# Attention groups of the first 1024 rows issued one pair of heads ahead, softmax factors on ScalarE and GpSimd, second residual sum on TensorE

## The edit

- The order of groups becomes 0, 1, 2, 3 of the first pair, then by turns a long group of pair p and a short group of pair p + 1, and at the end the long groups 5, 4, 7, 6 of the last pair alone. The feed-forward takes the groups as 0, 1, 2, 3, 4, 5, 6, 7.
- For this, the lower halves of keys and values and all projection weights get two buffers each. Room comes from fewer `turned` buffers (7 for 9) and from tighter rows of probabilities. Projections of the next pair are no longer bound to the last reader of the whole pair but to that of their own half.
- The softmax factors exp(lowest - chunk maximum) come from four small ScalarE activations with a bias, in place of a VectorE subtraction and one activation. The product with the row sums and the final scales go from VectorE to GpSimd.
- The second residual sum is an identity matmul into the bank of the down projection; the layer norm reads that bank in PSUM, which is held until ScalarE has applied the norm. VectorE's sum is gone.
- The scheduler's weights and some estimated durations are others.

```diff
--- before.py
+++ after.py
@@ -25,7 +25,7 @@
 GQ = GT * P
 BANK = 512
 RING = 7
-UNITS = 9
+UNITS = 7
 FF = 352
 BLK = 16
 FFK = [(0, 128), (128, 128), (256, 96)]
...
@@ -39,12 +39,16 @@
 
 
 
-
-ORDERS_OF_PAIRS = [[0, 1, 4, 5, 2, 3, 6, 7]] + [[4, 0, 5, 1, 6, 2, 7, 3]] * (PAIRS - 2) + [[4, 0, 5, 1, 6, 2, 7, 3]]
-LAST_ORDER = ORDERS_OF_PAIRS[LAST]
-SEQUENCE = [(p, g) for p in range(PAIRS) for g in ORDERS_OF_PAIRS[p]]
+SHORT, LONG, LAST_LONG = [0, 1, 2, 3], [4, 5, 6, 7], [5, 4, 7, 6]
+SEQUENCE = [(0, g) for g in SHORT]
+for _p in range(LAST):
+    for _pair in zip(LONG, SHORT):
+        SEQUENCE += [(_p, _pair[0]), (_p + 1, _pair[1])]
+SEQUENCE += [(LAST, g) for g in LAST_LONG]
+LAST_ORDER = SHORT + LAST_LONG
+
+FF_BUFFER = [0, 0, 0, 1, 0, 1, 0, 1]
 PLACE = {pg: n for n, pg in enumerate(SEQUENCE)}
-PROJECTIONS = [("q", 0), ("k", 0), ("q", 1), ("k", 1)]
 MAX_RUN = 1
 
 BOTH_HEADS = (LAST,)
...
@@ -102,14 +106,23 @@
 
 
 CHANGE = {"PE": 140, "ACT": 1300}
-HOLD = {"PE": 50, "ACT": 0}
-
...
+def hidden_free(x):
+
+    used = [y for y in range(x) if FF_BUFFER[y] == FF_BUFFER[x]]
+    if used:
+        return [("turn1", used[-1], 1)]
+    return [("P", LAST, "q", 1), ("P", LAST, "k", 1), ("V", LAST, 1)] if FF_BUFFER[x] == 1 else []
 
 
 def feed_forward_steps(steps):
...
@@ -134,7 +147,7 @@
         steps[("turn0", x)] = Step(pe, 300, [("fin0", x)] + old("up", 2, 1), 0, (("tc0", x),), "full")
         steps[("tc0", x)] = Step(a, 380, [("turn0", x)], 1)
         for t in range(GT):
-            steps[("up", x, t)] = Step(pe, 1250, [("tc0", x)] + old("turn1", 2, 1) + ([("up", x, 0)] if t else []),
+            steps[("up", x, t)] = Step(pe, 1250, [("tc0", x)] + ([("up", x, 0)] if t else []) + hidden_free(x),
                                        0, (("silu", x, t), ("prod", x, t)), "full")
             steps[("silu", x, t)] = Step(a, 460, [("up", x, t)], 0, mode="silu")
             steps[("prod", x, t)] = Step(v, 520, [("silu", x, t)] + ([("prod", x, 0)] if t else []), 0)
...
@@ -148,12 +161,11 @@
             last = ("q1", x, s)
         steps[("fin1", x)] = Step(pl, 1450, [last], 0)
         for t in range(GT):
-            steps[("turn1", x, t)] = Step(pe, 400, [("fin1", x)] + old("down", 2) + ([("turn1", x, 0)] if t else []),
+            steps[("turn1", x, t)] = Step(pe, 400, [("fin1", x)] + old("down", 2 - t) + ([("turn1", x, 0)] if t else []),
                                           0, (("tc1", x, t),), "full")
             steps[("tc1", x, t)] = Step(a, 640, [("turn1", x, t)], 1)
-        steps[("down", x)] = Step(pe, 700, [("tc1", x, 0), ("tc1", x, 1)], 0, (("sum", x),), "full")
-        steps[("sum", x)] = Step(v, 420, [("down", x)] + old("ln1b", 2), 0)
-        steps[("ln1a", x)] = Step(v, 950, [("sum", x)], 5)
+        steps[("down", x)] = Step(pe, 1150, [("tc1", x, 0), ("tc1", x, 1)], 0, (("ln1b", x),), "full")
+        steps[("ln1a", x)] = Step(v, 980, [("down", x)], 5)
         steps[("rs1", x)] = Step(pl, 1300, [("ln1a", x)], 0)
         steps[("ln1b", x)] = Step(a, 900, [("rs1", x)], 3)
 
...
-        for w, s in PROJECTIONS:
-            after = [last_s] if p > 0 else list(both("xcopy" if w == "q" else "lcopy", s))
-            steps[("P", p, w, s)] = Step(("PE",), 1716, after + follow(last_p), 2, both("pcopy", p, w, s), "column")
-            for h in range(2):
-                steps[("pcopy", p, w, s, h)] = Step(either, copy_of(BANK), [("P", p, w, s)], 2)
-            last_p = ("P", p, w, s)
         for s in range(2):
-            after = follow(last_m) if p > 0 else list(both("lcopy", s))
-            steps[("V", p, s)] = Step(("PE",), 1716, after + ([("V", p, 0)] if s else []), 1, both("vcopy", p, s),
-                                      "column")
+
+            ahead = (p - 1, p - 2) if s == 0 else (p - 1, p - 1)
+            for w, q in zip("qk", ahead):
+                if p == 0:
+                    after = list(both("xcopy" if w == "q" else "lcopy", s))
+                else:
+                    readers = SHORT if (w, s) == ("q", 0) else last_long(q)
+                    after = [last_scores(q, readers[-1])] if q >= 0 else []
+                steps[("P", p, w, s)] = Step(("PE",), 1716, after + follow(last_p), 2, both("pcopy", p, w, s), "column")
+                for h in range(2):
+                    steps[("pcopy", p, w, s, h)] = Step(either, copy_of(BANK), [("P", p, w, s)], 2)
+                last_p = ("P", p, w, s)
+            if p == 0:
+                after = list(both("lcopy", s))
+            else:
+                q = ahead[1]
+                after = [("M", q, last_long(q)[-1], units_of(last_long(q)[-1])[-1])] if q >= 0 else []
...
@@ -409,12 +440,14 @@
         x_lat = sb("x_lat", [C, 2 * T])
         xT, latT = x_lat[:, 0:T], x_lat[:, T:2 * T]
         qT = sb("qT", [P, T])
-        kT = sb("kT", [P, T])
-        v = sb("v", [P, NT, P])
-        WIDTH = {0: 768, 1: 1024, 4: 1792, 5: 2048}
-        probs_of = {g: sb(f"probs{g}", [P, GT, 2, w]) for g, w in WIDTH.items()}
-        for g in (2, 3, 6, 7):
-            probs_of[g] = probs_of[g - 2]
+        k_low = [sb(f"k_low{k}", [P, T // 2]) for k in range(2)]
+        k_high = sb("k_high", [P, T // 2])
+        v_low = [sb(f"v_low{k}", [P, NT // 2, P]) for k in range(2)]
+        v_high = sb("v_high", [P, NT // 2, P])
+
+
+        longest = [2, 3, 6, 7]
+        probs = [sb(f"probs{k}", [P, sum(2 * (GT * g + t + 1) * P for t in range(GT))]) for k, g in enumerate(longest)]
         turned = [sb(f"turned{k}", [P, 4 * GQ]) for k in range(UNITS)]
...
+        def probs_of(g, t, h, a, m, rows=slice(0, P)):
+
+            tiles_of = [GT * longest[BUFFER[g]] + k + 1 for k in range(GT)]
+            at = (2 * sum(tiles_of[:t]) + h * tiles_of[t]) * P + a
+            return probs[BUFFER[g]][rows, at:at + m]
+
+        def keys(p, rows, a, m):
+            half = T // 2
+            return k_low[p % 2][rows, a:a + m] if a < half else k_high[rows, a - half:a - half + m]
+
+        def values_of(p, j, n=1):
+
+            half = NT // 2
...
 
         @block.sync
         def _(sp):
             def load_qk(p):
-                sp.dma_start(w_qp[:, :], w_q[:, bass.ds(p * P, P)]).then_inc(wqk_loaded, 16)
-                sp.dma_start(w_kp[:, :], w_kv_up[:, bass.ds(p * P, P)]).then_inc(wqk_loaded, 16)
+                sp.dma_start(w_qp[p % 2][:, :], w_q[:, bass.ds(p * P, P)]).then_inc(wqk_loaded[p % 2], 16)
+                sp.dma_start(w_kp[p % 2][:, :], w_kv_up[:, bass.ds(p * P, P)]).then_inc(wqk_loaded[p % 2], 16)
 
             def load_v(p):
...
+                wait_filled(sp, ("P", p - 2, "k", 1))
+                load_qk(p)
+                wait_filled(sp, ("V", p - 2, 1))
                 load_v(p)
-                if p < LAST:
-                    wait_filled(sp, ("P", p) + PROJECTIONS[-1])
-                    load_qk(p + 1)
-                wait_filled(sp, ("O", p - 1, ORDERS_OF_PAIRS[p - 1][-1]))
+                wait_filled(sp, ("O", p - 2, LONG[-1]))
                 load_o(p)
             for x, g in enumerate(LAST_ORDER):
-                sp.wait_ge(normed[1], x + 1)
+                wait_read(sp, ("down", x))
...
@@ -632,14 +685,32 @@
             pool.affine_select(out=full, in_=full, compare_op=ALU.is_ge, fill=MASKED, base=HEAD - 2,
                                pattern=[[0, HEAD]], channel_multiplier=-1).then_inc(consts_made, 1)
 
+            def products(p, g):
+                nc_ = n_chunks(g)
+                last = [i for i in ORDERS["ACT"] if i[:3] == ("exp", p, g)][-1]
+                wait_read(pool, ("S",) + last[1:5], last[5])
+                pool.wait_ge(factor_ready, count(("X", p, g)))
+                pool.tensor_tensor(rowsum[:, g, :, :, 0:nc_], factor[:, g, :, :, 0:nc_], rowsum[:, g, :, :, 0:nc_],
+                                   ALU.mult).then_inc(product_ready, 1)
+
+            def row_scales(p, g):
+                nc_ = n_chunks(g)
+                pool.wait_ge(inverse_ready, count(("N", p, g)))
+                pool.tensor_tensor(scales[:, g, :, :, 0:nc_], factor[:, g, :, :, 0:nc_],
+                                   inverse[:, g, :, :].unsqueeze(3).to_broadcast([P, GT, 2, nc_]),
+                                   ALU.mult).then_inc(scales_ready, 1)
+
             def scale_rows(p, g, c):
-                pool.wait_ge(scales_ready, count(("scales", p, g)))
+                if n_chunks(g) > 1:
+                    pool.wait_ge(scales_ready, count(("C", p, g)))
+                else:
+                    pool.wait_ge(inverse_ready, count(("N", p, g)))
                 for t in range(GT):
                     a, m = chunk(GT * g + t, c)
                     for h in range(2):
-                        row = probs_of[g][:, t, h, a:a + m]
-                        pool.tensor_scalar(row, row, scales[:, g, t, h, c:c + 1], 1.0, ALU.mult,
-                                           ALU.mult).then_inc(rows_scaled, 1)
...
```

(150 more changed lines are left out.)

165 lines of the change are left out of this document (73 added, 92 removed), and 3 rows, old and new, of the table LEAN.

## The program it belongs to

```python
def _L0_attn_ref(x, w_kv_down, w_kv_up, w_q, w_out):        # x: (1, 2048, 128)
    latent_kv = x @ w_kv_down                                # rank 128
    kv = latent_kv @ w_kv_up
    k, v = (kv[..., :HD], kv[..., HD:])                      # 16 heads x 64
    ...
    att = jnp.einsum('bqhd,bkhd->bhqk', q, k) * scale
    att = jnp.where(causal, att, -jnp.inf)
    att = jax.nn.softmax(att, axis=-1)
    y = jnp.einsum('bhqk,bkhd->bqhd', att, v)
    return y.reshape(Bx, Tx, HD) @ w_out

def _L0_ffn_ref(x, w_gate, w_up, w_down):                    # 352 hidden
    gate = fp4_linear(x, w_gate)       # both operands: blocks of 16, max/6 as scale, rounded to the E2M1 grid
    y = fp4_linear(x, w_up)
    h = jax.nn.silu(gate) * y
    return fp4_linear(h, w_down)

x = _layernorm(x + attn(x)); x = _layernorm(x + ffn(x))
```

## Baseline

| | |
|---|---|
| time, median of 3 runs | 914.88 us (914.08 to 920.76) |
| the profiled execution's own time | 917.56 us |
| its span in the profile | 915.8 us |
| TensorE (PE) busy | 858.4 us, 94% |
| TensorE weight loads (PEld) busy | 555.5 us, 61% |
| VectorE (DVE) busy | 702.3 us, 77% |
| ScalarE (ACT) busy | 668.9 us, 73% |
| GpSimd (POOL) busy | 434.5 us, 47% |
| TensorE share of the chain that ended last | 84% |
| mean granted TensorE clock | 0.978 |

### Profiler output for the unedited kernel

The page is one execution under the profiler, slowest core; times in us unless marked ns, Lnnn a source line. Parts: engine busy times, 40 slices in busy tenths (PEclk is TensorE's granted clock), DMA queues, the critical chain, the costliest instruction groups (busy, mean ns, idle before and its releaser), DMA issues.

```text
span 915.8 us, 25066 instructions
## 1 busy us (share of the span) xinstructions
PE 858.4 (94%) x9993; PEld 555.5 (61%) x9993; DVE 702.3 (77%) x1484; ACT 668.9 (73%) x1911; POOL 434.5 (47%) x720
## 2 busy tenths in 40 slices
PE   7899999989999999999998999989998999998964
PEld 3455666546755666557754766547754766566643
DVE  3898676987699776977598767977588676998884
ACT  3987687857698777887695777857596776996633
POOL 0164834663405941663448440743447441539633
PEclk9999999999999999999999999999999999998976
DMA  3000000000000000000000000000000000000000
GB/s 86 8 5 2 8 2 8 2 8 1 8 2 1 8 3 7 2 7 3 7 1 1 8 2 7 2 8 1 8 1 2 3 1 4 2 2 7 14 1 29
DMA packets 10114, 6.45 MB, mean 7 GB/s; under 512 B 784, under 2 KB 10000, under 8 KB 10000
## 3 DMA queue, kind: packets, MB, share of 16 engines
q1 hardware_dynamic: 10000, 4.85, 1.9%
HBM read 3.75 MB, written 1.05 MB: 5 GB/s over the span
## 4 chain that ended last, share of the span: by engine, by line
PE 84%; DVE 4%; POOL 4%; ACT 4%; issue 3%; DMA 1%; SPq 0%; ACTq 0%; POOLq 0%; DVEq 0%
PE ring L980 27%; PE y_ps L1023 25%; PE ring L1005 15%; PE ring L950 7%; PE ring L1037 3%; PE ring L962 3%; POOL probs L641 3%; ACT probs L709 2%; PE ring L1118 1%; PE ring L1100 1%; DVE negmax L797 1%; DMA resid<-in_L_attn_x_dram 1%; PE ring L988 1%; POOL rstd L646 1%; POOL x_lat L657 1%
## 5 line engine op out<-in xcount | busy, mean ns | idle before, releaser
L641 POOL TENSOR_SCALAR probs<-probs,scales 128x512 f32<-128x512 f32 (+3 forms) x640 | 393.2, 638 | 381.8 <-DVE scales L827 350.9
L709 ACT ACTIVATE probs<-ring,negmax 128x512 f32<-128x512 f32 (+3 forms) x640 | 389.1, 636 | 43.3 <-DVE negmax L797 37.1
L797 DVE TENSOR_REDUCE negmax<-ring 128x1 f32<-128x512 f32 (+3 forms) x576 | 309.0, 602 | 29.8 <-PE ring L980 24.1
L980 PE MATMUL ring<-kT,qT 64*128 64x512 f32 (+3 forms) x1280 | 283.2, 555 | 5.4 <-ACT probs L709 4.0
L1023 PE MATMUL y_ps<-turned,v 128*64 128x256 f32 (+1 forms) x2304 | 257.4, 370 | 0.0
L1023 PEld LDWEIGHTS y_ps<-turned,v 128*64 128x64 f32 x2304 | 158.1, 137 | 76.0 <-issue 5.3
L980 PEld LDWEIGHTS ring<-kT,qT 64*128 64x128 f32 x1280 | 113.6, 186 | 118.1 <-issue 89.8
L785 DVE COPY turned<-ring 128x512 f32<-128x512 f32 (+1 forms) x228 | 139.7, 661 | 58.8 <-PE ring L1005 56.7
L683 ACT COPY turned<-ring 128x512 f32<-128x512 f32 (+1 forms) x348 | 170.9, 579 | 11.5 <-PE ring L1005 10.8
L1005 PE MATMUL ring<-ident,probs 64*128 64x64 f32 x4352 | 160.1, 226 | 9.9 <-issue 5.0
L1005 PEld LDWEIGHTS ring<-ident,probs 64*128 64x128 f32 x4352 | 147.7, 140 | 26.5 <-issue 20.4
(11 more groups left out here) (94 smaller groups left out, 559.5 us busy)
## 6 DMA issues: line engine op xcount, KB each, us to landing
resid<-in_L_attn_x_dram SPq DMA_DIRECT2D x2, 512.0 KB, 4.7
out_dram<-ffn SPq DMA_DIRECT2D x8, 128.0 KB, 1.8
w_qp<-in_L_attn_w_q_dram SPq DMA_DIRECT2D x8, 64.0 KB, 1.9
w_kp<-in_L_attn_w_kv_up_dram SPq DMA_DIRECT2D x8, 64.0 KB, 2.1
w_vp<-in_L_attn_w_kv_up_dram SPq DMA_DIRECT2D x8, 64.0 KB, 1.9
w_op<-in_L_attn_w_out_dram SPq DMA_DIRECT2D x8, 64.0 KB, 1.9
ffn<-in_L_ffn_w_down_dram SPq DMA_DIRECT2D x1, 176.0 KB, 2.8
ffn<-in_L_ffn_w_gate_dram SPq DMA_DIRECT2D x1, 128.0 KB, 3.2
```

Of the source, the lines that this page charges most:

```text
L641: pool.tensor_scalar(row, row, scales[:, g, t, h, c:c + 1], 1.0, ALU.mult, ALU.mult).then_inc(rows_scaled, 1)
L709: act.activation(probs_of[g][:, t, h, a:a + m], banks[bank_of(use, h)][:, 0:m], ACT.Exp, bias=negmax[:, g, t, h, c:c + 1], scale=1.0, accu ...
L797: ins = dve.tensor_reduce(negmax[:, g, t, h, c:c + 1], banks[bank_of(use, h)][:, 0:m], AX.X, ALU.max, negate=True)
L980: ins = pe.matmul(into[h][:, 0:m], qT[rows, i * P:(i + 1) * P], kT[rows, a:a + m], start=True, stop=not end)
```

## Measured

The kernel now needs 1.6% less time.

| | before | changed |
|---|---|---|
| time, median | 915.57 us (4 runs) | 900.58 us (4 runs, 900.34 to 900.86) |
| ratio | | 0.9837, 95% interval 0.9802 to 0.9871 |
| span of the profiled execution | 915.8 us | 898.5 us |
| TensorE busy | 858.4 us | 856.8 us |
| TensorE idle (span less busy) | 57.4 us | 41.7 us |

The account below looks back on a forecast made before the run. TensorE was taken to bound the kernel nearly everywhere, its 57.4 us of idle time being what could be won. Stall 5, clock 3 and projections 3, less 4 of costs, gave 7 us: 908 us, range 896 to 920 us.

Parts of the forecast that it names:

- Where TensorE has no gaps, taking the subtraction from VectorE buys nothing: Nearly everywhere in the kernel TensorE is busy, so removing VectorE's 35.9 us of subtraction was to gain nothing there.
- The freer projections return 3 us in the middle: Middle of the kernel: of some 20 us of TensorE idle time, less bound projections may return 3 us.
- The end stays, a serial chain that the last group must go through: Last 48 us from a group's norm at 867.8 us: small serial steps, TensorE mostly idle, unchanged in both kernels.
- The stall and the lower clock of 820 to 860 us should go, about 8 us: At 820 to 860 us, earlier feed-forwards were to remove the stall, about 5 us, and the lower clock, 3 us.
- Sixteen identity matmuls cost about 2 us: Down projections: sixteen added identity matmuls were to cost about 2 us, as twelve matmuls there take 1.55 us.
- seven buffers and a held bank: Two fewer turned buffers and a longer held bank, with the identity matmuls, were to cost perhaps 4 us in all.
- The way to the other side: TensorE waits for banks during early feed-forwards, ScalarE and VectorE loaded unevenly at the end: 10 us more, 925 us; slower 0.15.

## Looking back

### Why the prediction was right in its range and too low in its gain

The prediction was 908 us with a range of 896 to 920 us; 900.58 us were measured. It had the direction right, and TensorE as the engine that bounds the kernel; its gain of 7 us was half of the measured 15 us. That the number fell into a range of 24 us owes something to luck: the two parts that make up the gain, four stops of TensorE and a shorter tail, are not in its sum.

**The main cause.** Two things shorten the kernel, and in the traces they share the gain of 17.3 us about evenly. First, attention's last output projection comes 8.3 us sooner (874.5 to 866.2 us in the traces), chiefly since four stops of TensorE of 3.42 us each, 13.7 us, are gone (a VectorE subtraction held up ScalarE, and ScalarE's copies held up TensorE); some of this is offset by other small waits and the matmuls of the feed-forwards that now run in between. Second, the tail behind that projection is 9.0 us shorter (41.3 to 32.3 us). With the four ScalarE activations alone the first came nearly in full (866.9 us) and the second hardly (tail 40.7 us), at 909.5 us. With the order and the rest of the change but the old factor chain both came, at 901.3 us in the same session. Thus the order of groups with its early feed-forwards (and the sum on TensorE, which by itself moved the time by about 3 us at most) carries the whole gain; the move of the softmax factors takes away the same stops when made alone, and brings nothing measurable beside the order. The shares depend on the session: in the one where these two kernels ran, the kernel before took 924.8 us, so that they were 15.3 and 23.5 us faster, while by the one trace of before, of another session, the activations alone save 8.2 us of span. Only the 8.2 us between the two kernels are free of this. Of the 9.0 us of the tail some 3 us depend on the clock: with the same instructions the new order's tail took 35.1 us at a mean granted clock of 0.71 and 32.4 us at 0.86.

**"Where TensorE has no gaps, taking the subtraction from VectorE buys nothing."** This step failed. The subtraction's 35.9 us were read as a load on VectorE, 48 times 748 ns. They were 44 instances of 0.17 to 0.78 us and four of 6.15 us, each at a change from one pair to the next, each with ScalarE's copies queued behind it in order, each a stop of TensorE. The mean of 748 ns for 8 to 16 elements, beside 158 to 281 ns of the other small operations of the same chain, was the sign, and the page showed it. Twice the stop also cost clock: 8 projection matmuls took 3.61 us, and at the other stop 3.15 us, at a granted clock of 0.50 (1.2 GHz) in place of 1.89 us, after a wait of 3.42 us in which TensorE did nothing. After the other two stops they took 1.92 us. The Trainium skill's page "SBUF — State Buffer", section "Who interferes with whom", says that a VectorE instruction with two inputs in SBUF, the on-chip memory, contends with a GpSimd instruction that reads SBUF, and a reduction never does. The runs agree: with a subtraction that nobody reads added to the changed kernel the longest of 48 took 783 ns, with such a reduction in its place 173 ns. The Trainium skill's page has the loser blocked for the length of one instruction of the other; here one subtraction lasted through the rest of one row scaling and nine more of 0.59 to 0.70 us, until GpSimd's run of them ended, and the measurement decides.

**"The freer projections return 3 us in the middle."** The direction was right and the term mis-sized: idle time between 100 and 780 us fell from 19.9 to 9.9 us. The stops, not the freedom of the projections, account for it: the kernel before with the four activations alone, whose projections are as bound as ever, idles 10.2 us there.

**"The end stays, a serial chain that the last group must go through."** This step failed too, by 9.0 us. The chain is not the last group's alone. In the kernel before, the down projections of four groups and the up projections of two were still to do after the last output projection, and VectorE had 26.4 us of work in the 41.3 us; in the changed kernel the down projections of three groups, the up projections of two and 18.2 us of VectorE in 32.3 us. The backlog at the end is about one group shorter. With the feed-forwards of the four short groups held back until the pair before the last was through, the tail took 75.6 us and the kernel 937.35 us.

**"The stall and the lower clock of 820 to 860 us should go, about 8 us."** Right in kind: TensorE's idle time there fell from 5.6 to 2.0 us and the clock rose from 0.91 to 1.00. From 780 us to the last output projection the idle time is 8.3 us before and 7.8 us after, though, so the gaps have moved rather than gone, to 780 to 820 us among others, and the gain here is the clock, 0.96 to 0.98 in the mean.

**"Sixteen identity matmuls cost about 2 us."** Mis-sized: each is two instructions, 32 in all, and the down projection of a group takes 2.02 us in place of 1.55 us in the chain. TensorE's whole busy time with the sum back on VectorE was 1.0 us less, in a trace with a lower clock (0.988 against 0.993), so the price on the whole kernel stays open. That seven buffers and a held bank would cost 2 us more does not show in the traces: the scores' waits for a bank that ScalarE empties are 3.6 us in all, 4.0 us before. It was not tried by itself.

**The way to the other side**, waits for banks and uneven load on ScalarE and VectorE beside the feed-forwards, came about in small: no wait of TensorE between 100 and 780 us is over 0.63 us, but at 808 us it waits 2.5 us for a transposed tile that VectorE copies only after two maxima of 2.35 us together, and the granted clock is 0.64 in the 2 us from 810 us and 0.51 in the next. This is a part of the idle time that stayed between 780 us and the last output projection; a price of 10 us was feared.

### What to carry to other kernels

Look at the mean of small instructions before you write a group off as off the path: one of 8 to 16 elements with a mean several times that of its neighbours may hide a few very long instances, and where an in-order engine waits for them they can stop others too. Here four of 6.15 us stopped TensorE, while five of 4.5 us, for which ScalarE did not wait, stopped nobody. Two changes that each remove the same stop don't add up, so try each alone before keeping both. Where a second phase can start on finished parts, measure the tail from the last instruction of the first phase: its length shows the backlog. Here the tail got 9.0 us shorter, with 8.2 us less work of VectorE in it.

### What the runs showed of the hardware

- A VectorE subtraction of 8 fp32 elements with both inputs in SBUF took 6.15 us, in four instances the same to 0.01 us, while GpSimd scaled rows back to back, and it ended within 0.02 us of the end of GpSimd's run; a product of the same kind did so five times in another run, in 4.5 us. In the 19 other instances under the same load the subtraction took 0.18 to 0.56 us. At 392.5 us, also at a change of pairs, it took 0.36 us and ended with the row scaling during which it began. Why it wins in one case and loses for nine instructions in another was not found.
- In a tail of the same instructions the mean granted clock was 0.86 in one run and 0.71 in another, and the tail 32.4 and 35.1 us long.
- The kernel with the stops had medians of 915.57, 924.8 and 909.29 us in three sessions, the single runs of the second session 8.3 us apart; the changed one stayed within 0.6 us in its session, and the kernel with the four activations alone, which has no stops, within 0.8 us in the second. Why the kernel with the stops varies so was not found. So the 15 us gained hold for the first session; in the third the changed kernel with the sum back on VectorE was 5.9 us faster than the kernel before.
